# A graph network's layer ends: whole-layer steps against banks of 8 node blocks

### What does this kernel compute?

```
h = relu(layernorm(x));  x += gat(h, edges)                # layer 1
h = relu(layernorm(x))                                     # layer 2, two means over the in-edges
g = relu(mean(h[src] by dst) @ w1_l + b1 + h @ w1_r)
x += mean(g[src] by dst) @ w2_l + b2 + g @ w2_r
h = relu(layernorm(x))                                     # layer 3
x += concat(h, mean(h[src] * edge_attr by dst)) @ W.T + b
h = relu(layernorm(x))                                     # layer 4, attention with 8 heads
x += attention_layer(h, edges)   # scores a_src[src] + a_dst[dst], softmax by dst, two norms, a dense pair
```

### What does the change do?

`finish_mean` works by banks of 8 blocks (8, 8, 8, 1): VectorE makes the means bank by bank while ScalarE copies `h`; TensorE starts on the first bank, and multiplies a group of four blocks two groups behind its transposes; VectorE takes each finished bank, and for two of the three kinds of end also norms it there, with the squares on ScalarE. The norm that `tables3` began with is now in layer 3's end. The store of `hidden_rows` goes in eight pieces, each bank cut at 112 partitions as the store of the table already was. `tables3` goes by banks too, and its scatters begin with the first bank. The 16 small products of `wt3` and `at3` move to the start of `tile_sum`, and there GpSimd's memset of the sums and the five preparations of `Windows3` move behind the gathers of batch 0 and batch 1.

```diff
--- before.py
+++ after.py
@@ -220,17 +220,22 @@
     own(v.tensor_tensor(s.sq[:, :, :], s.cen[:, :, :], s.cen[:, :, :], ALU.mult))
     own(v.tensor_reduce(s.var[:, :], s.sq[:, :, :], AX.X, ALU.add))
     v.tensor_scalar(s.var[:, :], s.var[:, :], 1.0 / F, 1e-5, ALU.mult, ALU.add).then_inc(s.var_ready, 1)
+    norm_factor(nc, own, s)
+    own(v.tensor_tensor(y, s.cen[:, :, :], over(s.var[:, :].unsqueeze(2), (P, W, F)), ALU.mult))
+    if relu:
+        own(v.tensor_scalar(y, y, 0.0, None, ALU.max))
+def norm_factor(nc, own, s):
+    v = nc.vector
     s.norms += 1
     own.eng.wait_ge(s.root_ready, s.norms)
     own(v.reciprocal(s.root[:, :], s.root[:, :]))
     own(v.tensor_tensor(s.mean[:, :], s.root[:, :], s.root[:, :], ALU.mult))
     own(v.tensor_tensor(s.var[:, :], s.var[:, :], s.mean[:, :], ALU.mult))
     own(v.tensor_scalar(s.var[:, :], s.var[:, :], -0.5, 1.5, ALU.mult, ALU.add))
     own(v.tensor_tensor(s.var[:, :], s.var[:, :], s.root[:, :], ALU.mult))
-    own(v.tensor_tensor(y, s.cen[:, :, :], over(s.var[:, :].unsqueeze(2), (P, W, F)), ALU.mult))
-    if relu:
-        own(v.tensor_scalar(y, y, 0.0, None, ALU.max))
 
 
 def norm_root(nc, act, s, n):
@@ -1085,6 +1090,7 @@
         attr_in = s.sems("attr_in", RING)
         rows_in = m.rows_in
         windows3 = Windows3(nc, s, m)
+        vec_ps, vec_ready = s.ps("vec_ps"), s.sem("vec_ready")
         block = stack.enter_context(nc.Block())
 
         def tiles_of(b):
@@ -1116,9 +1122,11 @@
 
         @block.gpsimd
         def _(pool):
-            nc.gpsimd.memset(m.acc[:, :, 0:F], 0.0).then_inc(zeroed, 1)
-            windows3.gpsimd(pool)
             for b in range(batches):
+                if b == 1:
+                    nc.gpsimd.memset(m.acc[:, :, 0:F], 0.0).then_inc(zeroed, 1)
+                if b == 2:
+                    windows3.gpsimd(pool)
                 if b >= RING:
                     pool.wait_ge(sums_ready, finished(b))
                 for t in range(tiles_of(b)):
@@ -1155,6 +1163,8 @@
             one_hot(0)
             messages(0)
             dve.wait_ge(zeroed, 1)
+            dve.wait_ge(vec_ready, 1)
+            v.tensor_copy(m.vec3[:, :], vec_ps[0:F, 0:2 * H])
             for r in range(rounds_n):
                 if r == 16:
                     windows3.find_finish(dve)
@@ -1171,6 +1181,12 @@
         @block.tensor
         def _(pe):
             unpack = Unpack(nc, nc.tensor, mybir.EngineType.PE, m.tile_words, W)
+            for a in range(2):
+                for h in range(H):
+                    c = a * H + h
+                    last = nc.tensor.matmul(vec_ps[0:F, c:c + 1], m.wt3[:, h * F:(h + 1) * F], m.at3[:, c:c + 1],
+                                            start=True, stop=True)
+            last.then_inc(vec_ready, 1)
             for r in range(rounds_n):
                 if r == 17:
                     windows3.count_finished(pe)
@@ -1260,60 +1276,113 @@
 def finish_mean(nc, m, tag, weight, bias, kind):
 
 
     with ExitStack() as stack:
         s = Scope(nc, stack, tag, m.shared)
         norm_scratch(s)
         cat = s.sb("cat", [P, W, 2 * F])
+        turned_sb = s.sb("turned_sb", [2 * F, W * P])
         inv = s.sb("inv", [P, W])
         ps_t = [s.ps(f"ps_t{i}") for i in range(2)]
         ps_o = [s.ps(f"ps_o{i}") for i in range(4)]
-        dense = Dense(nc, s, m, ps_t, ps_o, "dense")
-        own_sem, rows_ready, written = s.sem("dve_step"), s.sem("rows_ready"), s.sem("written")
+        own_sem, means_in, h_in = s.sem("dve_step"), s.sem("means_in"), s.sem("h_in")
+        turned, copied, out_ready = s.sem("turned"), s.sem("copied"), s.sem("out_ready")
+        cen_ready, sq_ready, h_out, written = s.sem("cen_ready"), s.sem("sq_ready"), s.sem("h_out"), s.sem("written")
         block = stack.enter_context(nc.Block())
+        normed = kind != "hidden"
+        banks = [(w, min(8, W - w)) for w in range(0, W, 8)]
+        chunks = (W + 3) // 4
 
         @block.vector
         def _(dve):
             own, v = Own(dve, own_sem), nc.vector
+            def variance(i):
+                w, n = banks[i]
+                dve.wait_ge(sq_ready, i + 1)
+                own(v.tensor_reduce(s.var[:, w:w + n], s.sq[:, w:w + n, :], AX.X, ALU.add))
             if kind == "hidden":
                 own(v.tensor_copy(m.degree[:, :], m.acc[:, :, F]))
             own(v.tensor_scalar(inv[:, :], m.degree[:, :], 1.0, None, ALU.max))
             own(v.reciprocal(inv[:, :], inv[:, :]))
-            own(v.tensor_tensor(cat[:, :, 0:F], m.acc[:, :, 0:F], over(inv[:, :].unsqueeze(2), (P, W, F)), ALU.mult))
-            v.tensor_copy(cat[:, :, F:2 * F], m.h[:, :, :]).then_inc(dense.ready, 1)
-            dve.wait_ge(dense.out_ready, 1)
-            for w0, n, out in dense.banks():
-                b = over(bias.unsqueeze(1), (P, n, F))
-                if kind == "hidden":
-                    own(v.tensor_tensor(m.h[:, w0:w0 + n, :], out, b, ALU.add))
+            for w, n in banks:
+                v.tensor_tensor(cat[:, w:w + n, 0:F], m.acc[:, w:w + n, 0:F], over(inv[:, w:w + n].unsqueeze(2), (P, n, F)),
+                                ALU.mult).then_inc(means_in, 1)
+            if normed:
+                own(v.tensor_tensor(m.x[:, :, :], m.x[:, :, :], over(bias.unsqueeze(1), (P, W, F)), ALU.add))
+            for i, (w, n) in enumerate(banks):
+                dve.wait_ge(out_ready, i + 1)
+                out = ps_o[i][0:P, 0:n * F].rearrange("p (w f) -> p w f", f=F)
+                if normed:
+                    x, cen, mean = m.x[:, w:w + n, :], s.cen[:, w:w + n, :], s.mean[:, w:w + n]
+                    own(v.tensor_tensor(x, x, out, ALU.add))
+                    own(v.tensor_reduce(mean, x, AX.X, ALU.add))
+                    own(v.tensor_scalar(mean, mean, 1.0 / F, None, ALU.mult))
+                    v.tensor_tensor(cen, x, over(mean.unsqueeze(2), (P, n, F)), ALU.subtract).then_inc(cen_ready, 1)
+                    if i:
+                        variance(i - 1)
                 else:
-                    own(v.tensor_tensor(cat[:, w0:w0 + n, 0:F], out, b, ALU.add))
-                    own(v.tensor_tensor(m.x[:, w0:w0 + n, :], m.x[:, w0:w0 + n, :], cat[:, w0:w0 + n, 0:F], ALU.add))
-            if kind == "hidden":
-                own(v.tensor_scalar(m.h[:, :, :], m.h[:, :, :], 0.0, None, ALU.max))
-            if kind == "last":
-                layer_norm(nc, own, s, m.x[:, :, :], m.h[:, :, :])
-            v.memset(inv[:, :], 0.0).then_inc(rows_ready, 1)
+                    own(v.tensor_tensor(m.h[:, w:w + n, :], out, over(bias.unsqueeze(1), (P, n, F)), ALU.add))
+                    own(v.tensor_scalar(m.h[:, w:w + n, :], m.h[:, w:w + n, :], 0.0, None, ALU.max))
+            if normed:
+                variance(len(banks) - 1)
+                v.tensor_scalar(s.var[:, :], s.var[:, :], 1.0 / F, 1e-5, ALU.mult, ALU.add).then_inc(s.var_ready, 1)
+                norm_factor(nc, own, s)
+                for w, n in banks:
+                    h = m.h[:, w:w + n, :]
+                    own(v.tensor_tensor(h, s.cen[:, w:w + n, :], over(s.var[:, w:w + n].unsqueeze(2), (P, n, F)), ALU.mult))
+                    v.tensor_scalar(h, h, 0.0, None, ALU.max).then_inc(h_out, 1)
 
         @block.tensor
         def _(pe):
-            dense.pe_turn(pe, cat, 2 * F)
-            dense.pe_out(pe, 2 * F, weight)
+            for c in range(chunks + 2):
+                if c >= 2:
+                    pe.wait_ge(copied, c - 1)
+                if c < chunks:
+                    pe.wait_ge(means_in, c // 2 + 1)
+                    pe.wait_ge(h_in, c // 2 + 1)
+                    for w in range(4 * c, min(4 * c + 4, W)):
+                        o = (w % 4) * P
+                        last = nc.tensor.transpose(ps_t[c % 2][0:2 * F, o:o + P], cat[:, w, :], m.ident[0:P, 0:P])
+                    last.then_inc(turned, 1)
+                if c >= 2:
+                    done = min(4 * (c - 2) + 4, W)
+                    for w in range(4 * (c - 2), done):
+                        last = nc.tensor.matmul(ps_o[w // 8][0:P, (w % 8) * F:(w % 8 + 1) * F],
+                                                turned_sb[:, w * P:(w + 1) * P], weight, start=True, stop=True)
+                    if done % 8 == 0 or done == W:
+                        last.then_inc(out_ready, 1)
 
         @block.scalar
         def _(act):
-            dense.act(act, 2 * F)
-            if kind == "last":
+            def square(i):
+                w, n = banks[i]
+                act.wait_ge(cen_ready, i + 1)
+                nc.scalar.activation(s.sq[:, w:w + n, :], s.cen[:, w:w + n, :], ACT.Square).then_inc(sq_ready, 1)
+            for w, n in banks:
+                nc.scalar.activation(cat[:, w:w + n, F:2 * F], m.h[:, w:w + n, :], ACT.Copy).then_inc(h_in, 1)
+            for c in range(chunks):
+                act.wait_ge(turned, c + 1)
+                n = P * (min(4 * c + 4, W) - 4 * c)
```

(100 more changed lines are left out.)

### Where does the old version spend its time?

How to read it: one execution, slowest core, us unless ns; L and a number is a source line. 1 busy time by engine, 2 the same in 40 slices (tenths; PEclk the granted TensorE clock), 3 DMA queues, 4 the chain that set the end, 5 groups by cost and what they waited for, 6 DMA issues and landing times. The chain is left out here.

```text
span 5824.1 us, 58967 instructions
## 1 busy us (share of the span) xinstructions
PE 3344.0 (57%) x14332; PEld 2168.6 (37%) x14332; DVE 3534.1 (61%) x6569; ACT 2188.6 (38%) x3989; POOL 2242.3 (39%) x2086
## 2 busy tenths in 40 slices
PE   5666679999999999788225233334000443343564
PEld 3555534444444444455224232333000433333452
DVE  6999989999999999310226233333211664555676
ACT  4999968878787887100000000000000211111210
POOL 0000023333333333000467677772777056667200
PEclk8999989999999999899556555555555555555556
DMA  2555544444444443769212322212111011111011
GB/s 74 163 162 163 162 131 116 119 111 111 119 108 113 119 115 98 158 137 200 52 41 51 84 47 47 48 36 22 36 29 33 7 32 35 30 37 31 6 35 37
DMA packets 546253, 474.35 MB, mean 81 GB/s; under 512 B 185773, under 2 KB 439736, under 8 KB 545085
## 3 DMA queue, kind: packets, MB, share of 16 engines
q1 hardware_dynamic: 493723, 416.13, 28.3%
q0 software_dynamic: 52288, 55.34, 4.7%
HBM read 351.39 MB, written 119.84 MB: 81 GB/s over the span
## 5 line engine op out<-in xcount | busy, mean ns | idle before, releaser
L813 PE MATMUL l_sum_ps<-arena,sums 125*65 125x500 f32 (+1 forms) x2600 | 1137.9, 576 | 9.9 <-ACT arena L774 4.8
L1709 POOL DMA_INDIRECT l_rows<-table,tile_src x782 | 790.4, 1011 | 502.8 <-issue 231.9
L1126 POOL DMA_INDIRECT l_rows<-hidden_rows,tile_src x782 | 795.7, 1017 | 313.3 <-issue 232.7
L692 POOL COPY arena<-arena 125x750 f32<-125x750 f32 (+1 forms) x400 | 542.2, 1359 | 888.8 <-PE l_count_ps L802 859.2
L758 ACT ACTIVATE arena<-arena,far_left 125x750 f32<-125x750 f32 (+1 forms) x800 | 713.3, 939 | 281.0 <-DVE arena L711 281.0
L711 DVE SCALAR_TENSOR_TENSOR arena<-arena,far_past 125x750 f32<-125x750 f32 (+1 forms) x800 | 803.0, 1044 | 16.0 <-DMA arena<-score_rows 16.0
L1187 PE MATMUL l_sum_ps<-l_rows,l_hot 128*125 x1612 | 360.9, 414 | 759.5 <-issue 682.2
L722 DVE SCALAR_TENSOR_TENSOR arena<-arena,l_count_ps 125x750 f32<-125x750 f32 (+1 forms) x800 | 735.3, 960 | 96.2 <-ACT arena L763 48.8
L1902 PE MATMUL l_sum_ps<-l_rows,l_hot 128*128 x1962 | 484.7, 425 | 468.9 <-issue 280.4
L1824 DVE SCALAR_TENSOR_TENSOR acc<-acc,l_factor,l_sum_ps 128x65 f32 x981 | 276.3, 282 | 606.3 <-DMA found_index<-found_rows 432.2
L1187 PEld LDWEIGHTS l_sum_ps<-l_rows,l_hot 128*125 128x125 f32 x1612 | 341.5, 322 | 779.2 <-issue 778.6
(11 more groups left out here) (438 smaller groups left out, 3035.1 us busy)
## 6 DMA issues: line engine op xcount, KB each, us to landing
arena<-counts SPq DMA_DIRECT2D x300, 328.1 KB
counts<-arena SPq DMA_DIRECT2D x324, 284.4 KB
arena<-counts SPq DMA_DIRECT2D x21, 2843.8 KB
arena<-counts SPq DMA_DIRECT2D x100, 382.8 KB
l_attr<-edge_attr_in SPq DMA_DIRECT2D x97, 256.0 KB
arena<-score_rows SPq DMA_DIRECT2D x24, 732.4 KB
l_rows<-hidden_rows,tile_src POOLq DMA_INDIRECT x782
l_rows<-table,tile_src POOLq DMA_INDIRECT x782
```

Source lines behind the costliest of these rows:

```text
L692: g.tensor_copy(laid[k % 2][:, 0:n * P].rearrange("p (b v d) -> p b v d", b=n, d=D), raw[k % RAWS][:, 0:n * P].rearrange("p (v b d) -> p b ...
L813: last = nc.tensor.matmul(sum_ps[0:F + 1, c, 0:hi - lo], h_one[:, w, :], z[k % ZS][:, lo:hi], start=(w == 0), stop=(w == W - 1))
L1126: pool.indirect_dma_start(rows[:, b % RING, t, :], None, m.hidden_rows[:, :], bass.IndirectOffsetOnAxis(ap=m.tile_src[:, k:k + 1], axis=0) ...
L1709: pool.indirect_dma_start(rows[:, t % RING3, :], None, m.table3[:, :], bass.IndirectOffsetOnAxis(ap=m.tile_src[:, t:t + 1], axis=0)).then_ ...
```

### How long did it take before?

| stretch | from, us | to, us | length |
|---|---|---|---|
| layer 2, first `finish_mean` | 2583.67 | 2604.15 | 20.5 |
| layer 2, second `finish_mean`, with its store | 2773.76 | 2821.44 | 47.7 |
| layer 3, rounds of `tile_sum` | 2821.44 | 3981.72 | 1160.3 |
| layer 3, `finish_mean` | 3981.72 | 4003.77 | 22.1 |
| `tables3`, with its scatters | 4003.77 | 4074.85 | 71.1 |

### What happened to the run time?

Run time stayed within half a per cent, down by 0.49%.

The changed kernel takes 5830.44 us (median of 19 runs, 5821.7 to 5852.9), the kernel before, run beside it on the same chip, 5860.94 us (19 runs, 5823.96 to 5895.8). The ratio is 0.9951 [0.9933, 0.9970], about 29 us off (18 to 39). That lies within 1%, as forecast, but outside the range of 5764 to 5800 us. The median of 5831.12 us that the forecast started from was that of three of the 19 runs.

A forecast was written before the change was run, and what follows sets the result against it. Nothing is bound by one engine: the ends are chains of VectorE and TensorE waiting for each other, closed by a barrier. Gains of 6 + 20 + 1.5 + 23, about 51 us, off 5831.12 gave 5780 us, range 5764 to 5800.

The forecast's parts named there:

- Behind it layer 4 only starts earlier: Layer 4, behind the shortened ends: it would merely start sooner, so the sum of about 51 us comes off the time.
- the slower route of the forecast: Layer 3's rounds: moved GpSimd work more than doubles the 75.3 us of ring waits, half the other gains lost; 5855 us.
- Layer 2's ends: First end: TensorE starts about 3 us earlier, 6 us off; second end: earlier store in pieces, about 20 us off.
- Layer 3's end and tables: Layer 3's end: norm done near 23 us instead of 34, first scatter at 30 us, 23 us sooner.
- The chain: Layer 3's end up to the first scatter: norm near 23 us, first bank scored 6 to 7 us on, scatters at 30.

### Why was the prediction wrong: the ends lose what was forecast, the time only part of it?

**What made the kernel faster is that the dense ends of layers 2 and 3 are shorter.** Layer 2's first end took 12.7 us instead of 20.5; its second end, up to layer 3's first gather, 26.2 instead of 51.2; layer 3's end up to the first scatter 36.2 instead of 53.1. That is 49.7 us against about 29 in the time (0.9951 [0.9933, 0.9970]). Either half of the change alone makes the kernel faster: layer 2's ends 0.9951, layer 3's end with the tables 0.9959. And when 41 us of VectorE's work were added to the two ends ahead of layers 3 and 4 in the changed kernel, the ratio went back to 0.9992 [0.9968, 1.0016].

**The step that failed: "Behind it layer 4 only starts earlier", the sum of the gains taken for the gain.** The forecast put 51 us off the ends and all of them off the time, since the stages are closed by barriers. The runs show that only part arrives: for 49.7 us in the ends the time fell by 29 us (18 to 39), and by 33 (20 to 46) on another chip. Some 17 to 21 us are lost. Kernels with delays put in point the same way. With 20.5 us of VectorE's work added ahead of layer 3, or ahead of layer 4, the changed kernel stayed at 0.9941 and 0.9949, beside 0.9951 and 0.9943 without it; with both it lost about 29 of 41 us (roughly 10 to 48). Whether one such delay is free or is passed on in part is not settled: by averages over all chips one costs 8 of 20.5 us, both 26 of 41. Nor is it shown that the gains of the two halves fail to add: the ratios give 29 and 24 us for them, the averages 22 and 16, and 29 to 34 for the whole change.

If the rest of each traced execution stands for a median run, the lost time lies in the long stretches of gathers of layers 3 and 4, where the changed kernel has about 2762 us and the kernel before 2745. That is worked out from medians and single traces, not read from a row: these stretches vary by tens of microseconds between executions of one kernel.

**What it hangs on stays open.** Five explanations were looked at.
- Layer 3 does not absorb an earlier start: from its first gather to its end it took 1174 to 1193 us in every trace but two, whether it began at 2792 or at 2847 us. The two shorter ones, 1157 and 1143, are the kernel before in executions 29 to 35 us under its median. By layer 3's sixth round, 27.7 of the 32.5 us by which the gathers began earlier are still there (2948.21 against 2975.94).
- GpSimd's moved work does not show as the cause, and the slower route of the forecast, by which it upsets layer 3's rounds, did not come: GpSimd's waits for the ring of DMAs there are 81.6 us against 75.3, and with the old order the stretch was 1180.4 and 1192.9 us, against 1177.3. The wait of 20.1 us for TensorE is no sign of it either: with the old order there is one of 20.5 us. (The forecast's price for this route, 5855 us, does not follow from its terms: doubled waits, 75.3 us more, less half of the gains, 25, give about 5881.)
- Nor is it only scatter between executions: the changed kernel measured 0.9951 and 0.9943 on two occasions, and with all of the gain passed on it would be 0.9915, outside both intervals.
- A fixed 20 us that layer 4 waits away at its start is not borne out, and not excluded: with 24 of 25 scatters left out, layer 4 began another 23 us sooner after layer 3's end began, and 17 us of that showed (5815.11 against 5834.37 us, 0.9914 against 0.9943), but with an interval of roughly 4 us slower to 38 faster. The kernel before did not swallow such a step: 38 us of delay cost it 30 (19 to 41).
- The ends themselves vary with TensorE's clock, as told below, but that is worth about 2 of the missing microseconds. Over six traces of kernels with all the new ends, the three ends took 70.5 to 82.4 us less the delays put in, 76 in the mean, against 122 to 125 in three traces of the old ones.

The kernels with one half of the change and with one delay ran on a chip on which the changed kernel was not run. That its gain differs from chip to chip was not tested.

**The base.** The forecast subtracted from 5831.12 us, the median of three runs. On 19 runs the same kernel has 5860.94. Of the 50 us between the forecast of 5780 and the measured 5830, 30 are this base and 20 are gains that did not arrive. The ratio holds only the second error.

**Layer 2's ends: right in kind, the first one's size by the clock.** Forecast were 6 and 20 us; measured 7.8 and, with the GpSimd work that moved behind the first gathers, 25.0. Of these 25.0 us, 16.7 are the store's earlier start (19.7 us after the stage began instead of 36.4), 5.5 the shorter way from its first issue to the next stage, and 2.8 the moved GpSimd work. Before, one DMA over 125 partitions had 11.2 us from its issue to the next stage; now four banks, each cut at 112 partitions, go in eight pieces, and the next stage starts 5.8 us after the first piece is issued and 2.3 us after the last. No run separates the cut from the sending in banks. The windows show it (us, busy time of each engine, granted clock, DMA share, GB/s); the kernel before:

```profile
2811.00:2820.00 9.00, 0.00 (x0) 0.00 (x0) 0.00 (x0) 0.00 (x0) 0.00 (x0) 0.50 0.38 87
```

and after:

```profile
2786.50:2791.00 4.50, 0.00 (x0) 0.00 (x0) 1.80 (x6) 0.00 (x0) 0.00 (x0) 0.50 0.78 178
```

Twice the share and twice the rate, for the same bytes. The Trainium skill, "DMA: Bandwidth & Descriptors", in the section on why a DMA increments its semaphore by 16, says that a DMA issued by a hardware queue is spread over the largest number of engines up to 16 that divides the outer sizes of both sides. By that rule 125 partitions get 5 engines, and a piece of 112 gets 16. The trace leans the same way: 0.38 is a little over 5 of 16, and the pieces reach 0.78 in a stretch that holds their issues too.

The first end hangs on TensorE's clock. In the trace of the changed kernel the granted clock was 1.00 there, the upper level of 2.4 GHz, and the end took 12.7 us; in that of the kernel with layer 2's ends alone it was 0.51, nearly all at the lower level of 1.2 GHz, and the end took 19.5 us, only 1 us less than before:

```profile
2582.80:2595.60 12.80, 8.34 (x75) 7.97 (x75) 6.54 (x17) 5.51 (x11) 0.00 (x0) 1.00 0.01 2
```

```profile
2585.00:2604.50 19.50, 15.58 (x75) 15.16 (x75) 6.49 (x17) 5.57 (x11) 0.00 (x0) 0.51 0.00 1
```

Ahead of the end TensorE was busy for 18.87 of 22.8 us at 0.93 in the first and for 23.54 of 25.0 us at 1.00 in the second. Of seven traces with this end, five have 12.7 to 14.0 us and two 19.5. So the 7.8 us is near what most of these traces show, and two of the seven show 1.

**Layer 3's end and tables: right in kind, mis-sized.** Forecast were 23 us, the first scatter 30 us after the end began; measured 16.9, the scatter at 36.2. Two terms were off. The chain itself is nearer 32 than 30: that is what the same code took in two other kernels (31.8 with layer 2's old ends, 31.8 with one scatter). The other 4.4 us go with TensorE's clock. In the changed kernel the granted clock was 0.50, the lower level of 1.2 GHz, through the whole end, and eight products of it took 1.79 us; where it was 0.66 in the mean, the eight took 0.99. It stood at 0.50 ahead of the end in both; in the second it rose to 0.94 some 4 us after the end began, when TensorE had been busy for 2.85 of 4.0 us, and in the first it stayed, with 3.93 of 5.0 us busy. The windows of the changed kernel:

```profile
3970.00:4006.00 36.00, 24.36 (x114) 22.11 (x115) 21.43 (x48) 10.44 (x21) 0.00 (x0) 0.50 0.09 20
```

and of the one with layer 2's ends put back:

```profile
4019.00:4051.00 32.00, 18.95 (x116) 16.76 (x117) 21.50 (x49) 10.58 (x21) 0.39 (x1) 0.66 0.10 24
```

VectorE and ScalarE have nearly the same busy time in both; TensorE's is 24.36 us against 18.95. The kernel before had 0.63 in this end, and the forecast took its durations from there. Over seven traces of kernels with the new end, less the delays put into it, its length takes two values, 31.6 to 31.8 or 36.2 to 36.3 us, and what decides which was not looked for.

### What carries over to other kernels?

Shortening dense ends between long stretches of gathers pays, by starting the store early and sending it in pieces that keep more of the DMA engines busy (share 0.78 against 0.38). But stage lengths of one trace are not to be added up as time: the gather stretches behind vary by as much as the ends give, and the ends themselves by 7 us with TensorE's clock. Time each half alone and add a known delay back, all on one chip and beside the changed kernel: here that showed that only part of the gain arrives, which no row of either trace names, and left open how much of one delay is free. And take the base from many runs: three runs of this kernel had a median 30 us under that of 19.

### What did the runs show of the hardware that was not expected?

**Late releases in layer 3's rounds.** TensorE's sums of a round are recorded as done long before the engines that wait on them go on. After the change, TensorE:

```profile
2840.11 3.61 PE L1203 MATMUL l_sum_ps<-l_rows,l_hot 128*125 x16 [7.11 <-DVE l_rows L1151]
...
2850.70 3.61 PE L1203 MATMUL l_sum_ps<-l_rows,l_hot 128*125 x16 [6.98 <-issue]
...
2868.76 3.61 PE L1203 MATMUL l_sum_ps<-l_rows,l_hot 128*125 x16 [14.45 <-issue]
```

and VectorE, which adds each of the three rounds to the sums:

```profile
2863.51 1.31 DVE L1161 TENSOR_TENSOR sums<-sums,l_sum_ps 125x64 f32 x4 [13.42 <-DMA arena<-counts]
...
2907.61 1.32 DVE L1161 TENSOR_TENSOR sums<-sums,l_sum_ps 125x64 f32 x4 [39.46 <-DMA arena<-counts]
...
2948.21 1.32 DVE L1161 TENSOR_TENSOR sums<-sums,l_sum_ps 125x64 f32 x4 [35.95 <-DMA arena<-counts]
```

These are layer 3's fourth, fifth and sixth rounds. The sixth round's products end at 2872.4 and are used at 2948.2, 76 us later (the ends of TensorE's work are modelled, but the products take 3.6 us; the releaser in brackets is a DMA of earlier layers and cannot be the real one). The kernel before has the same three waits, 14.63, 39.10 and 35.27 us, two rounds earlier, and its sixth round is added at

```profile
2975.94 1.31 DVE L1153 TENSOR_TENSOR sums<-sums,l_sum_ps 125x64 f32 x4
```

which is 27.7 us later than after the change, where the gathers began 32.5 us sooner. In all five traces with GpSimd's old order the row of long waits ends with the fourth round, in all six with the new order with the sixth. What holds the release was not found.

**The same code varies.** The kernel before ran from 5823.96 to 5895.8 us in 19 runs, the changed one from 5821.7 to 5852.9. Over two traces of before, layer 3's stretch was 1156.7 and 1143.3 us and layer 4's 1555.4 and 1570.8.
